# Expert weights split during the two-way attention, x gathered by slot, and one slot tile fewer

### What does this kernel compute?

```python
# two-way attention
s = (c @ w_c + b_c)[:, :, None] + (q @ w_q + b_q)[:, None, :] + cq
a = softmax(s, axis=2)
c2q = einsum('bcq,bqd->bcd', a, q)
q2c = einsum('bc,bcd->bd', softmax(max(s, axis=2), axis=1), c)[:, None, :]
z = concatenate([c, c2q, c * c2q, c * q2c], -1) @ W_l.T + b_l
x = layernorm(x + z)
# mixture: 8 experts, each token takes its best 2, hidden size 1024
top_w, top_idx = top_k(x @ W_gate, 2)
for e in range(8):
    out += combine[..., e, None] * (gelu(x @ W_in[e] + b_in[e]) @ W_out[e] + b_out[e])
x = layernorm(x + out)
```

### What does the change do?

The two-way attention now holds the 16 parts of the last four experts' weights as well. For each batch SyncE loads four of them and GpSimd makes both halves, right after its copy of xb and ahead of the small power that the batch's norm needs. The big tiles of this stage lie in the room of the first four experts' weights. Rows of x go to DRAM in order of tokens, a store for each batch, the last one at the end of the stage. Route splits the other 16 parts (13 low halves on GpSimd, 3 on VectorE), and it no longer scatters: VectorE builds, from the slots, one-hot tables of the place in the tile and the tile, and 32 TensorE products of them give the token of each slot. In the experts stage GpSimd gathers the 128 rows of each tile with one indirect transfer, up to four tiles ahead, between its pieces. There are 39 slot tiles in place of 40.

```diff
-ZERO_COLS = 1024
-
-def two_way_attention(nc, k, w, x_slots, ready_dram):
+EXPERTS, HID = 8, 1024
+HC = HID // P
+W_IN = KD * HID
+W_ALL = W_IN + HC * D
+W_PART = 1024
+W_EACH = W_ALL // W_PART
+W_EARLY = EXPERTS // 2
+EARLY_PARTS = W_EARLY * W_EACH
+LATE_PARTS = (EXPERTS - W_EARLY) * W_EACH
+
+def part_columns(n):
+
+    at = n // W_EACH * 2 * W_ALL + n % W_EACH * W_PART
+    return slice(at, at + W_PART), slice(at + W_ALL, at + W_ALL + W_PART)
...
+def two_way_attention(nc, k, w, moe, x_rows, ready_dram):
...
+        spare = Spare(moe[:, 0:(EXPERTS - W_EARLY) * 2 * W_ALL])
+        m_early = moe[:, (EXPERTS - W_EARLY) * 2 * W_ALL:EXPERTS * 2 * W_ALL]
...
         chain = Chain(ctx, nc, "x_chain")
-        ready = MaskReady(ctx, nc, w, ready_dram, bank[6])
+        ready = MaskReady(ctx, nc, w, ready_dram, bank[6], spare)
+        raw = ready.mask[:, :, :, :].rearrange("p a t s -> p (a t s)").bitcast(F32)
+        raw_loaded = [ctx.semaphore(f"x_raw_loaded{n}") for n in range(4)]
+        raw_high, raw_low = ctx.semaphore("x_raw_high"), ctx.semaphore("x_raw_low")
+        rows_stored = ctx.semaphore("x_rows_stored")
         block = ctx.enter_context(nc.Block())
...
-            with sp.Fori(0, B // 2) as two:
-                for half in range(2):
-                    i = two * 2 + half
-                    norm.wait_finished(sp, i, 2)
-                    sp.dma_start(ctxb[:, half, :, :], w["ctx"][:, bass.ds(i * TILES, TILES), :]).then_inc(loaded[half].sem, 16)
-            sp.wait_ge(zero_set, 1)
-            reps = x_slots.shape[0] * D // P // ZERO_COLS
-            sp.dma_start(x_slots.rearrange("(p n) d -> p (n d)", p=P).rearrange("p (r c) -> p r c", r=reps),
-                         zeros[:, :].unsqueeze(1).broadcast_to([P, reps, ZERO_COLS])).then_inc(zeroed, 16)
-            ready.sync_end(sp)
-            sp.wait_ge(zeroed, 16)
+            def load_part(n):
+                e = EXPERTS - W_EARLY + n // W_EACH
+                if n >= 4:
+                    sp.wait_ge(raw_low, n - 3)
+                part = slice(n % W_EACH * W_PART, (n % W_EACH + 1) * W_PART)
+                sp.dma_start(raw[:, n % 4 * W_PART:(n % 4 + 1) * W_PART], w["moe_w"][e, :, part]).then_inc(raw_loaded[n % 4], 16)
+
+            def store_rows(i):
+                norm.wait_finished(sp, i, 0)
+                rows = x_rows[i * SEQ:(i + 1) * SEQ, :].rearrange("(t p) d -> p t d", p=P)
+                sp.dma_start(rows, k["x"][:, i * TILES:(i + 1) * TILES, :]).then_inc(rows_stored, 16)
+
+            for i in range(B):
+                norm.wait_finished(sp, i, 2)
+                sp.dma_start(ctxb[:, i % 2, :, :], w["ctx"][:, i * TILES:(i + 1) * TILES, :]).then_inc(loaded[i % 2].sem, 16)
+                if i == 0:
+                    ready.sync_end(sp)
+                for n in range(EARLY_PARTS // B):
+                    load_part(i * (EARLY_PARTS // B) + n)
+                if i >= 1:
+                    store_rows(i - 1)
+            store_rows(B - 1)
+            sp.wait_ge(rows_stored, 16 * B)
...
         @block.gpsimd
         def _(pool):
-            pool.memset(zeros[:, :], 0.0).then_inc(zero_set, 1)
-            with pool.Fori(0, B) as i:
+            def split(n):
+                high, low = part_columns(n)
+                part = raw[:, n % 4 * W_PART:(n % 4 + 1) * W_PART]
+                pool.wait_ge(raw_loaded[n % 4], n // 4 * 16 + 16)
+                pool.tensor_copy(m_early[:, high], part).then_inc(raw_high, 1)
+                pool.wait_ge(raw_high, n + 1)
+                pool.tensor_tensor(m_early[:, low], part, m_early[:, high], ALU.subtract).then_inc(raw_low, 1)
+
+            for i in range(B):
                 pool.tensor_copy(xb[:, :, :], k["xT"][:, :, batch_cols(i)]).then_inc(xb_ready.sem, 1)
+                for n in range(EARLY_PARTS // B):
+                    split(i * (EARLY_PARTS // B) + n)
                 norm.pool(pool, i)
...
-SLOT_TILES = CHOICES * ALL_TILES + EXPERTS
+SLOT_TILES = CHOICES * ALL_TILES + EXPERTS - 1
...
-POOL_PARTS = 12
-
-def route(nc, k, w, m, x_slots):
+POOL_PARTS = 13
+X_BUFFERS = 4
...
-            pool.wait_ge(slots_ready, 1)
-            for t in range(ALL_TILES):
-                for n in range(CHOICES):
-                    pool.indirect_dma_start(x_slots, bass.IndirectOffsetOnAxis(ap=m["slot"][:, n, t:t + 1], axis=0),
-                                            k["x"][:, t, :], None).then_inc(scattered, 16)
-            pool.wait_ge(scattered, 16 * CHOICES * ALL_TILES)
...
+            for n in range(CHOICES):
+                pe.wait_ge(at_ready, n + 1)
+                for t in range(ALL_TILES):
+                    last = pe.matmul(bank[3][:, 0:SLOT_TILES], at_pos[:, n, t, :], at_tile[:, n, t, :],
+                                     start=(n == 0 and t == 0), stop=(n == CHOICES - 1 and t == ALL_TILES - 1))
+            last.then_inc(tokens_found, 1)
...
-            for n in range(W_PARTS):
+            for n in range(LATE_PARTS):
                 act.wait_ge(w_loaded[n % 4], n // 4 * 16 + 16)
-                act.copy(m["wh"][:, n * W_PART:(n + 1) * W_PART], raw[:, n % 4, :]).then_inc(w_high, 1)
+                act.copy(m["w"][:, part_columns(n)[0]], raw[:, n % 4, :]).then_inc(w_high, 1)
...
-            dve.tensor_copy(m["slot"][:, :, :], slot_f[:, :, :]).then_inc(slots_ready, 1)
+            chain.link(dve.tensor_copy(m["slot"][:, :, :], slot_f[:, :, :]))
+            chain.link(dve.tensor_scalar(slot_pos[:, :, :], m["slot"][:, :, :], P - 1, None, ALU.bitwise_and))
+            chain.link(dve.tensor_copy(pos[:, :, :], slot_pos[:, :, :]))
+            chain.link(dve.tensor_tensor(in_tile[:, :, :], slot_f[:, :, :], pos[:, :, :], ALU.subtract))
+            chain.link(dve.tensor_scalar(in_tile[:, :, :], in_tile[:, :, :], 1.0 / P, None, ALU.mult))
+            for n in range(CHOICES):
+                grid = [P, ALL_TILES, SLOT_TILES]
+                chain.link(dve.tensor_tensor(at_tile[:, n, :, :], slot_tile_no[:, :].unsqueeze(1).broadcast_to(grid),
+                                             in_tile[:, n, :].unsqueeze(2).broadcast_to(grid), ALU.is_equal))
+                chain.do(dve.tensor_tensor(at_tile[:, n, :, :], at_tile[:, n, :, :], token_no[:, :].unsqueeze(2).broadcast_to(grid), ALU.mult))
+                grid = [P, ALL_TILES, P]
+                chain.link(dve.tensor_tensor(at_pos[:, n, :, :], pos_no[:, :].unsqueeze(1).broadcast_to(grid),
+                                             pos[:, n, :].unsqueeze(2).broadcast_to(grid), ALU.is_equal))
+                dve.sem_inc(at_ready, 1)
             grid = [P, TURNS * TABLE, EXPERTS]
             chain.link(dve.tensor_tensor(passed_ends[:, :, :], tile_no[:, :, :].rearrange("p q n -> p (q n)").unsqueeze(2).broadcast_to(grid),
                                          end[:, :].unsqueeze(1).broadcast_to(grid), ALU.is_ge))
             chain.link(dve.tensor_reduce(expert_f[:, :], passed_ends[:, :, :], AX.X, ALU.add))
-            for table, size in ((m["weights_at"], W_ALL), (m["bias_at"], HC)):
+            for table, size in ((m["weights_at"], 2 * W_ALL), (m["bias_at"], HC)):
                 chain.do(dve.tensor_scalar(table[:, :], expert_f[:, :], float(EXPERTS - 1), float(size), ALU.min, ALU.mult))
-            for n in range(POOL_PARTS, W_PARTS):
+            dve.wait_ge(tokens_found, 1)
+            chain.do(dve.tensor_copy(m["token"][:, :], bank[3][:, 0:SLOT_TILES]))
+            for n in range(POOL_PARTS, LATE_PARTS):
                 split(dve, n, w_low)
...
-            def load_x(j, half):
-                sp.wait_ge(x_low.sem, x_low.at(j, 1))
-                sp.dma_start(xt[:, half, :], x_slots[bass.ds(j * P, P), :]).then_inc(x_loaded[half].sem, 16)
-
...
-            with pool.Fori(0, PIECES // 2) as two:
-                for half in range(2):
-                    n = two * 2 + half
-                    wait_first(pool, raw_loaded[half].sem, raw_loaded[half].at(two, 16), k["passed"])
-                    pool.wait_ge(raw_stored[half].sem, raw_stored[half].at(two, 32))
-                    wait_first(pool, widened.sem, widened.at(n, 1), k["passed"])
-                    pool.tensor_copy(raw_high[:, half, :], raw[:, half, :]).then_inc(raw_cast.sem, 1)
-                    wait_first(pool, raw_cast.sem, raw_cast.at(n, 1), k["passed"])
-                    pool.tensor_tensor(raw_low[:, half, :], raw[:, half, :], raw_high[:, half, :], ALU.subtract).then_inc(raw_left.sem, 1)
+            def gather(j):
+                if j >= X_BUFFERS:
+                    pool.wait_ge(x_low.sem, x_low.at(j - X_BUFFERS, 1) + 2)
+                pool.indirect_dma_start(xt[:, j % X_BUFFERS, :], None, x_rows,
+                                        bass.IndirectOffsetOnAxis(ap=m["token"][:, j:j + 1], axis=0)
+                                        ).then_inc(x_loaded[j % X_BUFFERS].sem, 16)
+
+            def split_piece(n, half):
```

(166 more changed lines are left out.)

22 lines of the change are left out of this document (11 added, 11 removed).

### Where does the old version spend its time?

How to read it: one execution, slowest core, us unless ns; L and a number is a source line. 1 busy time by engine, 2 the same in 40 slices (tenths; PEclk the granted TensorE clock), 3 DMA queues, 4 the chain that set the end, 5 groups by cost and what they waited for, 6 DMA issues and landing times. The chain is left out here.

```text
span 1752.1 us, 28452 instructions
## 1 busy us (share of the span) xinstructions
PE 1427.0 (81%) x9526; PEld 828.9 (47%) x9527; DVE 875.4 (50%) x2030; ACT 568.6 (32%) x1128; POOL 269.0 (15%) x236
## 2 busy tenths in 40 slices
PE   8679998599950399999835659989899969999997
PEld 4346665355540378778724432333334324444544
DVE  3544452334337345455486559656565053636453
ACT  2023444221134234343322220645455622222221
POOL 0020000000057433332075200000000010101000
PEclk9889999799965699999956775998899989999999
DMA  6976300204047345453151067150500040000000
GB/s 157 201 164 101 109 24 1 97 12 162 1 144 271 121 131 155 135 147 95 51 158 54 30 91 107 57 53 9 55 7 1 1 196 0 12 0 12 0 12 12
DMA packets 78546, 137.82 MB, mean 79 GB/s; under 512 B 9220, under 2 KB 57341, under 8 KB 77181
## 3 DMA queue, kind: packets, MB, share of 16 engines
q1 hardware_dynamic: 69500, 122.97, 27.8%
q0 software_dynamic: 3072, 8.39, 1.4%
q10 hardware_dynamic: 5888, 5.31, 0.9%
HBM read 94.06 MB, written 42.21 MB: 78 GB/s over the span
## 5 line engine op out<-in xcount | busy, mean ns | idle before, releaser
L2395 DVE CUSTOM_DVE_ANT_0 c_masked<-c_bank,c_masks 128x512 f32<-128x512 f32 x256 | 165.5, 688 | 75.1 <-PE c_bank L2271 74.4
L2371 ACT ACTIVATE c_probs<-c_score 128x512 f32<-128x512 f32 x256 | 145.5, 602 | 109.8 <-PE c_score L2300 103.1
L1584 PE MATMUL e_h<-e_xh,m_wh 128*128 128x128 f16 x640 | 130.0, 225 | 0.1
L1584 PE MATMUL e_h<-e_xl,m_wh 128*128 128x128 f16 x640 | 127.3, 220 | 0.0
L1584 PE MATMUL e_h<-e_xh,m_wl 128*128 128x128 f16 x640 | 127.2, 220 | 0.0
L2271 PE MATMUL c_bank<-c_ks,c_qs 65*128 65x512 f16 x256 | 112.9, 446 | 7.5 <-PEq L47 5.5
L2588 DVE CAST f_high<-f_hf 128x512 bf16<-128x512 f32 x96 | 44.4, 463 | 144.7 <-ACT f_hf L2569 143.7
L1636 ACT ACTIVATE e_hf<-e_h,e_b_in 128x128 f32<-128x128 f32 x320 | 91.5, 369 | 76.8 <-PE e_h L1584 76.7
L803 DVE TENSOR_REDUCE a_mx<-a_max 128x4 f16<-128x512 f32 (+2 forms) x192 | 79.1, 463 | 66.2 <-PE a_max L589 65.4
L2299 PE MATMUL c_score<-c_masks,ident 128*128 128x512 f16 x256 | 100.7, 393 | 11.4 <-DMA c_ks<-k_parts 10.8
L777 ACT ACTIVATE a_probs<-a_score 128x512 f32<-128x512 f32 x112 | 67.1, 599 | 120.8 <-PE a_score L622 120.8
(11 more groups left out here) (369 smaller groups left out, 2893.1 us busy)
## 6 DMA issues: line engine op xcount, KB each, us to landing
g_raw<-in_moe_w SPq DMA_DIRECT2D x32, 512.0 KB, 4.0
e_raw<-in_ffn_w SPq DMA_DIRECT2D x32, 352.0 KB, 3.4
ffn_high<-e_raw_high SPq DMA_DIRECT2D x32, 176.0 KB, 1.9
ffn_low<-e_raw_low SPq DMA_DIRECT2D x32, 176.0 KB, 2.0
f_wl<-ffn_low SPq DMA_DIRECT2D x1, 5632.0 KB, 22.8
x_slots<-x_zeros SPq DMA_DIRECT2D x1, 5120.0 KB, 16.2
e_xt<-x_slots SPq DMA_DIRECT2D x40, 128.0 KB, 2.1
y_slots<-e_y ACTq DMA_DIRECT2D x40, 128.0 KB
```

Source lines behind the costliest of these rows:

```text
L1584: last = pe.matmul(hb[half * GROUPS + g][:, n * P:(n + 1) * P], weights(ws, base + (c * HID + hc * P), P), xs[:, half, c * P:(c + 1) * P], ...
L2371: act.activation(probs[:, n % 2, h, :], score[p % SCORE_BANKS][:, :], ACT.Exp).then_inc(exp_done.sem, 1)
L2395: dve.tensor_tensor_reduce(masked[:, u % 2, :], banks[u % MAX_BANKS][:, :], mask_q[:, t, :], 1.0, MASKED, ALU.add, ALU.max, mx[:, t, h:h + ...
```

### How fast was the old version?

| | |
|---|---|
| three runs, median | 1760.39 us (1754.13 to 1763.95) |
| profiled execution | 1753.87 us, span 1752.1 us |
| TensorE matmul busy | 1427.0 us (81%) |
| VectorE busy | 875.4 us (50%) |
| ScalarE busy | 568.6 us (32%) |
| GpSimd busy | 269.0 us (15%) |
| TensorE busy from 494 to 594 us (route) | 17.28 us, granted clock 0.50 |
| TensorE busy from 720 to 820 us (experts) | 92.30 us, granted clock 1.00 |
| TensorE busy from 411 to 452 us (one batch of the two-way attention) | 38.80 us, granted clock 0.96 |

### Faster or slower?

New time over old: 0.9931, so faster.

The changed kernel takes 1749.21 us (median of 12 runs, 1741.4 to 1753.73) against 1759.39 us before (median of 12 runs). The ratio is 0.9931, with a 95% interval of 0.9913 to 0.995: some 10 us faster, where 19 were forecast.

The account below looks back on a forecast made before the run. TensorE was taken to bound experts and nearly each two-way attention batch, VectorE's slots and then GpSimd's scatters to bound route. 1760.4 - 32 - 6.3 + 2.5 + 1.5 + 15 = 1741 us, range 1720 to 1757.

Parts of the forecast that it names:

- Route, forecast -32 us: Route stage: without scatters, VectorE would end near 555.5 us and the experts begin near 559.5, minus 32 us.
- The two-way attention, forecast +15 us: Batch heads of the two-way attention: VectorE waits for GpSimd's four splits, about 4 us for each batch, 15 in all.
- One tile fewer, forecast -6.3 us: Experts stage: one slot tile fewer saves 6.3 us, the distance of two tiles.
- Store of rows and first gather, forecast +2.5 and +1.5 us: Last store of rows before route adds about 2.5 us; first gather, replacing a plain load after the barrier, about 1.5.
- The other side, forecast at 1779 us: Two-way attention: nearly all 53 us of GpSimd splitting delays the softmax path, about 1779 us; slower by over 0.5%: 0.06.

### Why was the prediction right in its direction and twice as high in its gain?

The main cause of the measured outcome, a gain of only 10 us: route became 35 us shorter, and two costs gave most of it back. GpSimd's early splits held up VectorE at the head of the batches of the two-way attention (21 us), and the new single tensor of expert weights, addressed as base plus a constant, made each slot tile 0.29 us longer (9 us from the first tile to the last, more than the one tile that was saved). With the splits moved behind the softmax alone the kernel took 1725.9 us; with two tensors alone it took 1737.1 us; the changed kernel takes 1749.2 us, the one before 1759.4. Both together were not run.

The forecast was a sum: -32 us for route, -6.3 for a tile, +15 for the two-way attention, +2.5 and +1.5 for a store and a first gather, 19 us of gain in all. That the time lay well inside its range of 1720 to 1757 us was partly luck: the terms of the tile and of the two-way attention were 14 us too good together, and 6 of these came back in route (3.3) and behind the experts' tiles (2.9), where nothing was forecast.

- **Route, forecast -32 us, measured -35.3.** The step was that VectorE would set its end once the scatters were gone, near 555.5 us in the old count, with the next stage 4 us later. It does: in the changed kernel the last VectorE operation of route ends at 585.6 us, which is 555.1 in the old count, and the experts' first follows at 586.8. The time between was 1.2 us and not 4. The 2048-element comparison, forecast at 2.6 us from a 640-element one of 0.82, took 2.29. What the forecast did not say is that the scatters hid another chain: before, the loads and splits kept VectorE busy until 578.0 us, 13.6 before the stage's end. With all 32 parts split in route, and no scatter, route still takes 87.6 us against 93.6. The other 29 of the 35 us came only with the early split on top.

- **The two-way attention, forecast +15 us, measured +21.0.** The mechanism was right, and its size too small. In the trace GpSimd's casts (1.04 to 1.23 us each) and subtractions (2.13 to 2.39) hold up VectorE's TENSOR_SCALAR operations from SBUF to SBUF, each by less than one subtraction: a division of 0.49 us took 1.07, 2.08 and 2.15, the four of the norm 5.40 in place of 2.07. The batches became 6.9, 5.3 and 6.0 us longer, the first only 2.8, because its splits wait for loads that come late (350.8 us, behind its softmax). The forecast counted 4 us for each. The cause is shown by the kernel in which only the start of the splits moved (and with it that of their loads), behind the softmax and the weights w14 made from it: the norm is at 2.07 us again, the stage at 175.15 us against 175.19 before the change. Not every VectorE operation was held up: in the changed kernel the four reductions from a PSUM bank took 2.47 us beside the splits (2.71 before), and in the kernel with moved splits a sum of a PSUM bank and x took its usual 0.42 us, and the statistics their usual 0.43. What sets these apart from the divisions, no run shows.

- **One tile fewer, forecast -6.3 us, measured +1.8 for the same stretch.** This is the step that failed: it took the tile's 6.33 us as given and counted only the tiles. The change also put the high and the low halves of an expert side by side in one tensor, and wrote the index as base plus W_ALL. A tile then takes 6.62 to 6.65 us. Two kernels show this from both sides: the changed one with two tensors has tiles of 6.34 us, the old one with one tensor has tiles of 6.59 and 6.66 us and takes 1772.6 us against 1760.6 (ratio 1.0062). The rival, that the gathers slow the tiles, falls with both, and with a late tile of the changed kernel, which takes 6.65 us from 835.38 on, when GpSimd's last gather (issued at 830.27 us, 4.5 us at most to its landing) is over. The address and the place of the low halves changed together in both kernels; which of the two costs the time, no run shows. The rows below show where in a tile it is lost.

The changed kernel, second half of a tile's first layer, starts of the products with a high half:

```profile
716.34 0.22 PE L1665 MATMUL e_h<-e_xl,m_w 128*128 128x128 f16 x1
...
716.59 0.22 PE L1665 MATMUL e_h<-e_xl,m_w 128*128 128x128 f16 x1
...
716.85 0.22 PE L1665 MATMUL e_h<-e_xl,m_w 128*128 128x128 f16 x1
```

The kernel before, at the same point of a tile:

```profile
717.22 0.22 PE L1584 MATMUL e_h<-e_xl,m_wh 128*128 128x128 f16 x1
...
717.45 0.22 PE L1584 MATMUL e_h<-e_xl,m_wh 128*128 128x128 f16 x1
...
717.69 0.22 PE L1584 MATMUL e_h<-e_xl,m_wh 128*128 128x128 f16 x1
```

Three products take 0.25 to 0.26 us after and 0.23 to 0.24 before, at a granted clock of 1.00 in both. At the start of a tile three products take 0.17 us in both kernels, and this pace holds longer before (to 716.3 us, for a tile begun at 714.77) than after (to 715.5 us, for one begun at 714.16). The 24 wider products of the second layer start 0.11 us apart in both, so the whole 0.29 us lies in the 48 products of 128 columns of the first. Why the pace changes within a tile, no run shows: that TensorE's sequencer sets it was the author's theory, and the runs measured its 0.29 us, not its cause.

- **Store of rows and first gather, forecast +2.5 and +1.5 us, measured +3.1 and +2.2.** The last store, issued at 524.45 us, ends the two-way stage: the next begins at 528.5. A gather lands 4.2 us after its issue (median), where a plain load of x took 2.1.

- **The other side, forecast at 1779 us.** For it nearly all of the splits' 53 us would have had to delay the softmax. They delayed the stage by 21: in the last batch each stretched division ended 0.3 us behind one GpSimd instruction, and TensorE, which had scores of the next batch to make meanwhile, waited 3.7 us for the divisions, and 0.7 before the change.

### What carries over to other kernels?

In this kernel idle time of GpSimd was not free while VectorE ran short TENSOR_SCALAR operations from SBUF to SBUF (a division of 0.49 us took up to 2.15). It was free where VectorE read PSUM (a sum in 0.42 us, with a split beside it and without), took statistics (0.43 us) or was idle: put a GpSimd split next to such operations, by a wait, and look in the timeline for small VectorE operations whose duration grew to that of a GpSimd one. When work at the end of a stage is removed, look for the next chain that ends there, since its length bounds the gain. And in a loop of short matmuls whose weights are picked at run time, measure a change of their layout and address by itself: one that leaves every product as it was cost 0.29 us in 6.33 here.

### What did the runs show that was not expected?

- The address form or place of the low halves costs 4.6% of a tile of 72 products (0.29 us of 6.33), though the profile shows TensorE busy all through such a tile in both kernels.
- TensorE stands still for up to 2 us at the head of each loop turn of four tiles, before and after the change: some 15 us from 600 to 860 us, more than the whole gain. The profile names no engine or transfer that it waits for; by the code it is the place where the turn's weight offsets are read, and whether that read takes the time was not tried.
- The same 16 splits cost 21 us at the head of the batches, and nothing 25 us later in each of them (175.15 us against 175.19), on the same engines.
- In a part of the kernel that was not changed, the profiled executions differ by up to 6.4 us in when the next stage begins (317.24 and 323.65 us), with a granted clock of 0.83 against 1.00 over 50 us of it. All four profiles of the changed kernel and its variants lie at 321.0 to 323.7 us there, those of the kernel before and its variant at 317.2 and 317.8; one execution of each does not settle whether the change has a part in that. A single pair of profiles would have shown a gain of 3.6 us in place of 10.
